# Second attention of a two-layer gated cross-attention kernel: VectorE applies both normalisations, GpSimd keeps the sum and the power

## The chip, the cores and the metric

One core of a Trainium2 chip. The time is that of one execution on the device in microseconds; the time of before is the median of three runs, 535.08 us (533.9 to 536.02). The engines are TensorE (PE in the profile; PEld is its weight load), VectorE (DVE), ScalarE (ACT), GpSimd (POOL) and SyncE (SP).

## The reference, cut to what matters

32 batches of 128 rows with 128 columns pass through two layers: a gated attention and a feed-forward part with chosen experts, then a second gated attention and a second feed-forward part. All is float32. What the change touches lies in the second layer:

```
def _layernorm(x, axis=-1, eps=1e-05):
    m = jnp.mean(x, axis=axis, keepdims=True)
    v = jnp.var(x, axis=axis, keepdims=True)
    return (x - m) / jnp.sqrt(v + eps)

x = x + tanh(g_xattn[1]) * _L1_xattn_ref(_layernorm(x), ctx, ctx, ...)   # 16 heads of 8, softmax over 77 keys
x = x + tanh(g_ffn[1]) * _L1_ffn_ref(_layernorm(x), tile_sigs, W, b)     # each row: one of 8 products, by argmax
```

So each batch is normalised twice in the second layer: once ahead of the queries (in the kernel xn2, from x2) and once ahead of the choice among eight maps (xn3, from x3).

## The kernel before, in words

The kernel has three stages: attend_0 and feed_forward_0 (up to about 230 us) and attend_1, the second attention with its feed-forward part. In attend_1 every engine has a fixed order of steps per turn, written out by hand and handed to `pipeline`: each step has a lag, and in turn i a step with lag l works on batch i - l. All tiles exist twice (u = 0 and 1). The engines meet only by semaphores. TensorE computes scores, transposes probabilities, weighs the values and multiplies by the eight maps; some TensorE, ScalarE and VectorE work of the first feed-forward part is spread over the first turns (`shared`).

The path of the first norm of a batch: GpSimd adds x2 (`stream`, L1684), VectorE takes its statistics (`stats2`, L1552 and L1555: mean and variance in mv2), GpSimd computes in `inv_std` four operations on one column each: variance plus epsilon (L1697), minus the mean (L1698), the power -1/2 (L1700) and the product of the last two, the shift (L1702). ScalarE applies scale and shift to x2 (`norm2`, L1488) and TensorE transposes xn2 (`norm_T`, L1316), as the last step of its turn. The second norm goes the same way: VectorE's `residual` (L1602, L1604, L1607), GpSimd's `inv_std` again, ScalarE's `norm3` (L1494), TensorE's `norm3_T` (L1391).

The orders around the change, by line in the code:

- TensorE, from one turn into the next: the second map product (L1409), queries (L1320), transposed probabilities (L1344), heads_T (L1370), picked_bias (L1425), scores (L1330, L1334), norm3_T (L1391, which also waits until VectorE's add_bias of the batch before has emptied the bank), probs_T(1) (L1344), mixed_T (L1375), norm_T (L1316); next turn: signature (L1395), weigh (L1358) and so on to the first map product (L1409).
- VectorE: choose (L1614 to L1621), bias(0) (L1564), maxima(0) (L1574), residual (L1602 to L1607), pick(0) (L1632), bias(1) (L1564), stats2, pick(1) (L1635), maxima(1) (L1574), add_bias (L1641), mix (L1590, L1592), subtract(1) (L1581).
- ScalarE: probabilities (L1482), norm2, the copies out of PSUM (norm3_T L1510, mixed_T, norm_T), the exponentials (L1472), heads, queries, norm3.
- GpSimd: inv_std of the first norm with lag 1, values (L1670), total (L1710, L1712, L1716), keys (L1659), with_bias (L1689), stream (L1684), inv_std of the second norm with lag 4.
- SyncE loads y and stores the result; the change doesn't touch it.

Behind the last batches TensorE, VectorE and GpSimd have orders of their own (`drain`), with small products that only keep TensorE busy (L1431).

Of the kernel before, what the change touches and what calls it, by code (L numbers as in the profile page):

```python
# [22 lines left out]
ALU = mybir.AluOpType  # L23
ACT = mybir.ActivationFunctionType
AX = mybir.AxisListType

B, S, D = 32, 128, 128
# [108 lines left out]
def wait(eng, sem, value):  # L136

    if isinstance(value, int) and value <= 0:
        return
    eng.wait_ge(sem, value)  # L140
# [1090 lines left out]
def attend_1(nc, sb, sem, sems, bank, out, m, f, units):  # L1231

    X, K1T, VF, power, ident = (m[k] for k in ("X", "K1T", "VF", "power", "ident"))
# [1 line left out]
    headmask, biasQ, padR, onesb, routed = (m[k] for k in ("headmask", "biasQ", "padR", "onesb", "routed"))  # L1235
    wq1, qscale, qbias, wo1, bo1 = (m[k] for k in ("wq1", "qscale", "qbias", "wo1", "bo1"))
    sgn, w2, b2, rankrow = (m[k] for k in ("sgn", "w2", "b2", "rankrow"))
    started, eps, minus = m["s_set"], m["eps"], m["minus"]
    two = range(2)
    x2 = [sb(f"x2{u}", [128, D]) for u in two]  # L1240
    x2b = [sb(f"x2b{u}", [128, D]) for u in two]
# [1 line left out]
    mv2 = [sb(f"mv2{u}", [128, 2]) for u in two]  # L1243
    v2e = [sb(f"v2e{u}", [128, 1]) for u in two]
    r2 = [sb(f"r2{u}", [128, 1]) for u in two]
    nm2 = [sb(f"nm2{u}", [128, 1]) for u in two]
    nb2 = [sb(f"nb2{u}", [128, 1]) for u in two]
    xn2 = [sb(f"xn2{u}", [128, D]) for u in two]
    xn2T = [sb(f"xn2T{u}", [128, S]) for u in two]
    QT = [sb(f"QT{u}", [128, S]) for u in two]  # L1250
# [17 lines left out]
    mv3 = [sb(f"mv3{u}", [128, 2]) for u in two]  # L1268
    v3e = [sb(f"v3e{u}", [128, 1]) for u in two]
    r3 = [sb(f"r3{u}", [128, 1]) for u in two]  # L1270
    nm3 = [sb(f"nm3{u}", [128, 1]) for u in two]
    nb3 = [sb(f"nb3{u}", [128, 1]) for u in two]
    xn3 = [sb(f"xn3{u}", [128, D]) for u in two]
    xn3T = [sb(f"xn3T{u}", [128, S]) for u in two]
    am = [sb(f"am{u}", [128, 4, T]) for u in two]
# [11 lines left out]
    bSS = m["banks"][:, 0:2, 0:HG * SK]  # L1287
    NHF = 2
    HH = NH // NHF
    s = sems("d", "set clear x2 x2b st2 mv2 v2 nb2 xn2 xT xTs q qs kb vp sc sb mx su lo ex pT pTs pv os oT "  # L1290
                  "rd ao aT aTs y x3 st3 mv3 v3 nb3 xn3 zT zTs sg am oh hT hTs f pk fb x3b s2 res")
    st_o = [sem(f"d_out{u}") for u in two]
    l_y = [sem(f"d_y{u}") for u in two]
    h = units["s"]
# [154 lines left out]
    def act_program(act):  # L1449
        def shared(place):  # L1450
            def stage(b, u):
                for n in range(*(ACT_SHARED.get((place, b), (0, 0)) if isinstance(b, int) else (0, 0))):
                    j, k = divmod(n, HC)
                    units["silu"](act, EARLY + j, k)
            return stage

        def norm_T(b, u):
            act.wait_ge(s["xT"], b + 1)
            wait(act, s["q"], b - 1)
            nc.scalar.activation(xn2T[u][:, :], bA[:, 0:128], ACT.Copy).then_inc(s["xTs"], 1)  # L1460

        def queries(b, u):
            act.wait_ge(s["q"], b + 1)
            wait(act, s["sc"], N * (b - 1))
            nc.scalar.activation(QT[u][:, :], bA[:, 0:128], ACT.Identity, bias=qbias[:, 0:1],
                                 scale=qscale[:, 0:1]).then_inc(s["qs"], 1)

        def exps(h):
            def stage(b, u):
                act.wait_ge(s["lo"], 1 * b + h + 1)  # L1470
                for head in range(h * HH, (h + 1) * HH):
                    last = nc.scalar.activation(SC[u][:, head, :], SC[u][:, head, :], ACT.Exp, bias=top[u][:, head:head + 1])  # L1472
                last.then_inc(s["ex"], 1)
            return stage

        def probs_T(n):
            def stage(b, u):
                half, end = divmod(n, 2)
                act.wait_ge(s["pT"], N * b + n + 1)
                wait(act, s["pv"], N * (b - 1) + 2 * half + 2)  # L1480
                k = slice(HG * S, BH * S) if end else slice(0, HG * S)
                nc.scalar.activation(PT[half][:, k], bP[end][:, 0:k.stop - k.start], ACT.Exp if half else ACT.Copy).then_inc(s["pTs"], 1)  # L1482
            return stage

        def norm2(b, u):
            act.wait_ge(s["nb2"], b + 1)
            wait(act, s["xT"], b - 1)
            nc.scalar.activation(xn2[u][:, :], x2[u][:, :], ACT.Identity, bias=nb2[u][:, 0:1],  # L1488
                                 scale=r2[u][:, 0:1]).then_inc(s["xn2"], 1)

        def norm3(b, u):
            act.wait_ge(s["nb3"], b + 1)
            wait(act, s["zT"], b - 1)
            nc.scalar.activation(xn3[u][:, :], x3[u][:, :], ACT.Identity, bias=nb3[u][:, 0:1],  # L1494
                                 scale=r3[u][:, 0:1]).then_inc(s["xn3"], 1)

        def heads(b, u):
            act.wait_ge(s["pv"], N * (b + 1))
            wait(act, s["oT"], b - 1)
            nc.scalar.activation(OS[u][:, :, :].rearrange("p c s -> p (c s)"), bO[:, 0:HALVES * S], ACT.Copy).then_inc(s["os"], 1)  # L1500

        def mixed_T(b, u):
            act.wait_ge(s["aT"], b + 1)
            wait(act, s["y"], b - 1)
            nc.scalar.activation(AOT[u][:, :], bB[:, 0:128], ACT.Copy).then_inc(s["aTs"], 1)

        def norm3_T(b, u):
            act.wait_ge(s["zT"], b + 1)
            wait(act, s["f"], 2 * (b - 1))
            nc.scalar.activation(xn3T[u][:, :], row_bank(b)[:, 0:128], ACT.Copy).then_inc(s["zTs"], 1)  # L1510

        def choice_T(b, u):
            act.wait_ge(s["hT"], b + 1)
            wait(act, s["fb"], b - 1)
            nc.scalar.activation(OHT[u][:, :], row_bank(b)[0:T, 0:128], ACT.Copy).then_inc(s["hTs"], 1)  # L1515

        pipeline(act, B, [
            (shared("pe0"), 0), (probs_T(0), 2), (shared("norm2"), 0), (norm2, 0), (norm3_T, 4),
            (probs_T(1), 2), (mixed_T, 3), (shared("xTs"), 0), (norm_T, 0), (probs_T(2), 2), (choice_T, 4),
            (probs_T(3), 2), (exps(0), 1), (heads, 2), (shared("qs"), 0), (queries, 0), (norm3, 3)])  # L1520

    def clear(dve):
        for u in two:
# [9 lines left out]
    def dve_program(dve):  # L1533
# [14 lines left out]
        def stats2(b, u):  # L1548
            apart(dve, started)
            dve.wait_ge(s["x2"], b + 1)  # L1550
            wait(dve, s["nb2"], b - 1)
            nc.vector.bn_stats(st2[u][:, :], x2[u][:, :]).then_inc(s["st2"], 1)  # L1552
            apart(dve, started)
            dve.wait_ge(s["st2"], b + 1)
            nc.vector.bn_aggr(mv2[u][:, :], st2[u][:, :]).then_inc(s["mv2"], 1)  # L1555

        def bias(h):
            def stage(b, u):
# [37 lines left out]
        def residual(b, u):  # L1596
            dve.wait_ge(s["y"], b + 1)
            dve.wait_ge(s["x2b"], b + 1)
            wait(dve, s["x3b"], b - 1)
            wait(dve, s["nb3"], b - 1)  # L1600
            wait(dve, s["xn3"], b - 1)
            nc.vector.tensor_tensor(x3[u][:, :], bB[:, 0:128], x2b[u][:, :], ALU.add).then_inc(s["x3"], 1)  # L1602
            dve.wait_ge(s["x3"], b + 1)
            nc.vector.bn_stats(st3[u][:, :], x3[u][:, :]).then_inc(s["st3"], 1)  # L1604
            apart(dve, started)
            dve.wait_ge(s["st3"], b + 1)
            nc.vector.bn_aggr(mv3[u][:, :], st3[u][:, :]).then_inc(s["mv3"], 1)  # L1607
# [30 lines left out]
        def add_bias(b, u):  # L1638
# [2 lines left out]
            nc.vector.scalar_tensor_tensor(out=x3b[u][:, :], in0=choice_bank(b)[:, 0:128], scalar=dead[:, bass.ds(b, 1)],  # L1641
                                           in1=x3[u][:, :], op0=ALU.add, op1=ALU.add).then_inc(s["x3b"], 1)

        drain = {B + 2: [(choose, 5), (residual, 4), (pick(0), 5), (mix, 3), (pick(1), 5), (add_bias, 5)],
                 B + 3: [(residual, 4), (choose, 5), (pick(0), 5)],
                 B + 4: [(choose, 5), (pick(1), 6), (add_bias, 6), (pick(0), 5), (pick(1), 5), (add_bias, 5)]}
        pipeline(dve, B, [
            (choose, 5), (shared("bias0"), 0), (bias(0), 2), (shared("max0"), 0), (maxima(0), 2),
            (residual, 4), (pick(0), 5), (shared("bias2"), 0), (bias(1), 2),
            (shared("stats2"), 0), (stats2, 0), (pick(1), 5), (shared("max1"), 0), (maxima(1), 2),  # L1650
            (add_bias, 5), (shared("mix"), 0), (mix, 3), (shared("sub1"), 0), (subtract(1), 2)], drain=drain)

    def pool_program(pool):
        pool.wait_ge(s["set"], 1)
# [34 lines left out]
            nc.gpsimd.tensor_tensor(x2b[u][:, :], x2[u][:, :], bo1[:, :], ALU.add).then_inc(s["x2b"], 1)  # L1689

        def inv_std(x):
            mv, ve, nm, r, nb, ready, mid, shift, used = x

            def stage(b, u):
                pool.wait_ge(s[ready], b + 1)
                wait(pool, s[used], b - 1)
                nc.gpsimd.tensor_tensor(ve[u][:, :], mv[u][:, 1:2], eps[:, :], ALU.add).then_inc(s[mid], 1)  # L1697
                nc.gpsimd.tensor_tensor(nm[u][:, :], mv[u][:, 0:1], minus[:, :], ALU.mult).then_inc(s[mid], 1)  # L1698
                pool.wait_ge(s[mid], 3 * b + 2)
                nc.gpsimd.tensor_tensor(r[u][:, :], ve[u][:, :], power[:, 0:1], ALU.pow).then_inc(s[mid], 1)  # L1700
                pool.wait_ge(s[mid], 3 * b + 3)
                nc.gpsimd.tensor_tensor(nb[u][:, :], nm[u][:, :], r[u][:, :], ALU.mult).then_inc(s[shift], 1)  # L1702
            return stage

        inv2 = inv_std((mv2, v2e, nm2, r2, nb2, "mv2", "v2", "nb2", "xn2"))
        inv3 = inv_std((mv3, v3e, nm3, r3, nb3, "mv3", "v3", "nb3", "xn3"))

        def total(b, u):
            pool.wait_ge(s["pk"], 2 * b + 2)
# [71 lines left out]
```

## Time and profile before

| what | value |
|---|---|
| median of three runs | 535.08 us |
| the profiled execution | 537.64 us |
| its span | 535.8 us |
| TensorE busy | 487.5 us (91%) |
| VectorE busy | 386.4 us (72%) |
| GpSimd busy | 345.1 us (64%) |
| ScalarE busy | 297.6 us (56%) |
| chain that ended last | TensorE 48%, VectorE 1%, GpSimd 1% |

Busy shares are averages over stages that have different limits. The ends of matmuls are modelled, so a TensorE that is shown as busy may wait for a short time all the same. The idle time ahead of an operation stands in brackets behind it, with what ended it.

### The profile page before, as it was taken

What the parts mean: (1) busy time and instruction counts of PE and PEld (TensorE: products, weight loads), DVE (VectorE), ACT (ScalarE), POOL (GpSimd) and SP (SyncE); (2) the same over time, 40 slices, a digit from 0 to 9 for tenths busy, and PEclk for the clock granted to TensorE, in tenths of its full rate; (3) what the DMA queues carried; (4) which work ended last, traced back from release to release, by engine and by line L of the source; (5) the groups of instructions that cost most, each with busy time, mean ns of one, the idle gap of its engine ahead of it and who ended that gap; (6) DMA issues with size and microseconds to landing.
All of it is one profiled execution on the core that took longest, in us unless ns stands there. A gap on an engine that the chain in (4) does not pass through costs nothing.

```text
span 535.8 us, 12410 instructions
## 1 busy us (share of the span) xinstructions
PE 487.5 (91%) x3395; PEld 305.5 (57%) x3395; DVE 386.4 (72%) x1178; ACT 297.6 (56%) x979; POOL 345.1 (64%) x813
## 2 busy tenths in 40 slices
PE   6958986887799999979999999999999999999993
PEld 5947875454455566556655556555555555556541
DVE  3879999571533334335899999999999999999852
ACT  3645665400125555425776766767667676766620
POOL 5554687875004555544678878788787878878542
PEclk9988798878799999996999999999999999999998
DMA  8875440022104422210000000000000000000000
GB/s 229 160 106 152 112 140 21 26 61 60 35 10 120 114 76 74 57 39 10 7 16 12 21 15 18 21 12 21 11 23 21 12 22 11 21 17 7 10 6 15
DMA packets 33923, 25.77 MB, mean 48 GB/s; under 512 B 8104, under 2 KB 31280, under 8 KB 33824
## 3 DMA queue, kind: packets, MB, share of 16 engines
q1 hardware_dynamic: 30864, 19.48, 15.1%
q0 software_dynamic: 2272, 4.67, 2.8%
q10 hardware_dynamic: 720, 0.83, 0.6%
q8 instruction: 29, 0.48, 0.4%
q14 instruction: 38, 0.31, 0.2%
HBM read 16.89 MB, written 8.39 MB: 47 GB/s over the span
## 4 chain that ended last, share of the span: by engine, by line
PE 48%; DVE 1%; POOL 1%; issue 1%; POOLq 0%; ACT 0%; DVEq 0%
PE bank L1409 12%; PE bank L1358 8%; PE bank L1344 8%; PE bank L1334 6%; PE bank L1425 2%; PE bank L1395 2%; PE bank L1330 2%; PE bank L1391 1%; PE bank L1375 1%; PE bank L1379 1%; PE bank L1370 1%; PE bank L1320 1%; PE bank L1414 1%; PE bank L1316 1%; PE bank L1431 1%
## 5 line engine op out<-in xcount | busy, mean ns | idle before, releaser
L1014 POOL DMA_INDIRECT routed<-ys,to x39 | 37.3, 957 | 63.1 <-DVE ys L1219 39.8
L1472 ACT ACTIVATE wgu<-wgu,top 128x77 f32<-128x77 f32 x256 | 67.4, 347 | 15.2 <-DVE top L1574 15.2
L1409 PE MATMUL bank<-w,xn3T 128*128 128x512 f32 x128 | 71.7, 644 | 0.0
L1482 ACT ACTIVATE PRT<-bank 128x512 f32<-128x512 f32 (+1 forms) x128 | 54.5, 426 | 29.7 <-PE bank L1344 29.1
L1344 PE MATMUL bank<-cst,wgu 128*128 128x128 f32 x320 | 60.1, 286 | 0.3 <-ACT wgu L1472 0.3
L1564 DVE TENSOR_TENSOR wgu<-bank,biasQ 128x616 f32<-128x616 f32 x64 | 50.8, 794 | 9.5 <-PE bank L1334 7.7
L1358 PE MATMUL bank<-PRT,VP 128*32 128x128 f32 x1024 | 54.5, 285 | 0.1
L1574 DVE TENSOR_REDUCE top<-wgu 128x8 f32<-128x616 f32 x64 | 50.2, 785 | 1.1
L1334 PE MATMUL bank<-KB,QT 32*128 32x308 f32 x256 | 50.2, 433 | 0.0
L1214 DVE TENSOR_TENSOR hid<-actg,bank 128x256 f32<-128x256 f32 x39 | 16.4, 421 | 42.5 <-issue 21.3
L1344 PEld LDWEIGHTS bank<-cst,wgu 128*128 128x128 f32 x320 | 37.7, 142 | 14.8 <-issue 13.6
L1710 POOL TENSOR_TENSOR wgu<-V 128x256 f32<-128x256 f32 x32 | 37.8, 1181 | 6.5 <-DVE V L1635 6.5
L1080 PE MATMUL bank<-wgu,xsT 128*128 x78 | 40.8, 605 | 0.4 <-ACT xsT L1122 0.4
L875 POOL DMA_INDIRECT sorted_x<-XN,slot x32 | 32.4, 1011 | 8.5 <-issue 8.3
L1670 POOL TENSOR_TENSOR VP<-XN,cst 128x64 f32<-128x64 f32 x128 | 36.6, 317 | 0.0
L1358 PEld LDWEIGHTS bank<-PRT,VP 128*32 128x32 f32 x1024 | 20.1, 108 | 24.1 <-issue 19.1
L1689 POOL TENSOR_TENSOR x2b<-x,rows 128x128 f32<-128x128 f32 x32 | 14.5, 454 | 24.3 <-DVE x L1602 24.3
L1039 ACT ACTIVATE sg<-bank 128x512 f32<-128x512 f32 x12 | 7.1, 596 | 39.1 <-PE bank L1022 26.1
L1096 PE MATMUL bank<-wdn,hidT 128*128 x156 | 26.0, 289 | 1.1 <-ACT hidT L1132 1.1
L1409 PEld LDWEIGHTS bank<-w,xn3T 128*128 128x128 f32 x128 | 19.1, 188 | 13.3 <-ACT OHT L1515 6.9
L1581 DVE TENSOR_TENSOR wgu<-wgu,top 128x616 f32<-128x616 f32 x32 | 26.3, 820 | 0.0
L1127 ACT ACTIVATE actg<-bank 128x256 f32<-128x256 f32 x39 | 15.0, 383 | 20.4 <-PE bank L1080 19.9
(230 smaller groups left out, 1271.4 us busy)
## 6 DMA issues: line engine op xcount, KB each, us to landing
xs<-sorted_x SPq DMA_DIRECT2D x39, 64.5 KB
wgu<-in_wgu SPq DMA_DIRECT2D x4, 512.0 KB
y<-routed SPq DMA_DIRECT2D x32, 64.0 KB, 1.8
out<-res SPq DMA_DIRECT2D x32, 64.0 KB, 1.7
ctxT<-in_ctxT SPq DMA_DIRECT2D x16, 77.0 KB, 3.4
mask<-in_mask SPq DMA_DIRECT2D x16, 77.0 KB, 3.9
wdn<-in_wdn SPq DMA_DIRECT2D x2, 512.0 KB
X<-in_x SPq DMA_DIRECT2D x1, 768.0 KB, 5.4
```

The costliest lines, as they stand in the source:

```text
L1014: nc.gpsimd.indirect_dma_start(routed, bass.IndirectOffsetOnAxis(ap=to[:, t:t + 1], axis=0), ys[t % WAYS][:, :], None).then_inc(st_y[t % W ...
L1080: nc.tensor.matmul(bH[t % 2][:, :], xsT[t % 2][:, :], wgu[:, bass.ds(experts[t], 1), :], start=True, stop=True).then_inc(e["h"], 1)
L1334: nc.tensor.matmul(bS[i][:, 0:HG * SK], QT[u][rows, :], KB[u][rows, :, :], start=False, stop=True).then_inc(s["sc"], 1)
L1344: last = nc.tensor.transpose(bP[end][:, i * 128:i * 128 + 128], SB[u][:, c, :], ident)
L1358: last = nc.tensor.matmul(bO[32 * j:32 * j + 32, half * S:half * S + S], VP[u][:, half, j, end, :, :].rearrange("p t r -> p (t r)"), PT[ha ...
L1409: nc.tensor.matmul(map_bank(b, k)[:, :], xn3T[u][:, :], w2[:, k * HT:(k + 1) * HT, :], start=True, stop=True).then_inc(s["f"], 1)
L1472: last = nc.scalar.activation(SC[u][:, head, :], SC[u][:, head, :], ACT.Exp, bias=top[u][:, head:head + 1])
L1482: nc.scalar.activation(PT[half][:, k], bP[end][:, 0:k.stop - k.start], ACT.Exp if half else ACT.Copy).then_inc(s["pTs"], 1)
L1564: nc.vector.tensor_tensor(half(SC[u][:, k, :]), bSS.rearrange("p c (h k) -> p c h k", h=HG), half(biasQ[:, k, :]), ALU.add).then_inc(s["sb ...
L1574: nc.vector.tensor_reduce(top[u][:, k], SC[u][:, k, :], AX.X, ALU.max, negate=(h == 0)).then_inc(s["mx" if h else "lo"], 1)
L1670: last = nc.gpsimd.tensor_tensor(VP[u][:, c, :, end, :, 0:HD], VF[:, first:first + HG, bass.ds(b, 1), :].to_broadcast([128, HG, 2, HD]), o ...
L1710: nc.gpsimd.tensor_tensor(sum2[u][:, :, :], picked[u][:, 0:2, :], picked[u][:, 2:4, :], ALU.add).then_inc(s["s2"], 1)
```

## The change

GpSimd's `inv_std` is left with two operations, the sum and the power. The tiles for the negated mean and the shift go. The normalisation is one VectorE operation, (x - mean) * r, for each norm; ScalarE's norm2 and norm3 go. In VectorE's order norm3 stands behind pick(1) and norm2 behind mix, ahead of the subtraction; in the drain norm3 stands behind mix, and one turn later behind pick(0).

```diff
-            (shared("pe0"), 0), (probs_T(0), 2), (shared("norm2"), 0), (norm2, 0), (norm3_T, 4),
+            (shared("pe0"), 0), (probs_T(0), 2), (shared("norm2"), 0), (norm3_T, 4),
             (probs_T(1), 2), (mixed_T, 3), (shared("xTs"), 0), (norm_T, 0), (probs_T(2), 2), (choice_T, 4),
-            (probs_T(3), 2), (exps(0), 1), (heads, 2), (shared("qs"), 0), (queries, 0), (norm3, 3)])
+            (probs_T(3), 2), (exps(0), 1), (heads, 2), (shared("qs"), 0), (queries, 0)])
...
+        def norm2(b, u):
+            dve.wait_ge(s["r2"], b + 1)
+            wait(dve, s["xT"], b - 1)
+            nc.vector.tensor_scalar(xn2[u][:, :], x2[u][:, :], mv2[u][:, 0:1], r2[u][:, 0:1], ALU.subtract,
+                                    ALU.mult).then_inc(s["xn2"], 1)
+
+        def norm3(b, u):
+            dve.wait_ge(s["r3"], b + 1)
+            wait(dve, s["zT"], b - 1)
+            nc.vector.tensor_scalar(xn3[u][:, :], x3[u][:, :], mv3[u][:, 0:1], r3[u][:, 0:1], ALU.subtract,
+                                    ALU.mult).then_inc(s["xn3"], 1)
...
             wait(dve, s["x3b"], b - 1)
-            wait(dve, s["nb3"], b - 1)
             wait(dve, s["xn3"], b - 1)
...
-        drain = {B + 2: [(choose, 5), (residual, 4), (pick(0), 5), (mix, 3), (pick(1), 5), (add_bias, 5)],
-                 B + 3: [(residual, 4), (choose, 5), (pick(0), 5)],
+        drain = {B + 2: [(choose, 5), (residual, 4), (pick(0), 5), (mix, 3), (norm3, 4), (pick(1), 5), (add_bias, 5)],
+                 B + 3: [(residual, 4), (choose, 5), (pick(0), 5), (norm3, 4)],
...
-            (shared("stats2"), 0), (stats2, 0), (pick(1), 5), (shared("max1"), 0), (maxima(1), 2),
-            (add_bias, 5), (shared("mix"), 0), (mix, 3), (shared("sub1"), 0), (subtract(1), 2)], drain=drain)
+            (shared("stats2"), 0), (stats2, 0), (pick(1), 5), (norm3, 4), (shared("max1"), 0), (maxima(1), 2),
+            (add_bias, 5), (shared("mix"), 0), (mix, 3), (norm2, 0), (shared("sub1"), 0), (subtract(1), 2)], drain=drain)
...
                 nc.gpsimd.tensor_tensor(ve[u][:, :], mv[u][:, 1:2], eps[:, :], ALU.add).then_inc(s[mid], 1)
-                nc.gpsimd.tensor_tensor(nm[u][:, :], mv[u][:, 0:1], minus[:, :], ALU.mult).then_inc(s[mid], 1)
-                pool.wait_ge(s[mid], 3 * b + 2)
-                nc.gpsimd.tensor_tensor(r[u][:, :], ve[u][:, :], power[:, 0:1], ALU.pow).then_inc(s[mid], 1)
-                pool.wait_ge(s[mid], 3 * b + 3)
-                nc.gpsimd.tensor_tensor(nb[u][:, :], nm[u][:, :], r[u][:, :], ALU.mult).then_inc(s[shift], 1)
+                pool.wait_ge(s[mid], b + 1)
+                nc.gpsimd.tensor_tensor(r[u][:, :], ve[u][:, :], power[:, 0:1], ALU.pow).then_inc(s[done], 1)
```

## Rows read from the trace of the kernel before

**Rows 1.** Stretches: length, each engine's busy us (instructions), TensorE's granted clock, DMA

```profile
core 0: us, PE busy (x) PEld busy (x) DVE busy (x) ACT busy (x) POOL busy (x), PEclk, DMA share, GB/s
240.00:250.00 10.00, 9.98 (x39) 6.75 (x38) 4.82 (x11) 5.35 (x15) 4.50 (x15) 0.53 0.05 14
...
300.00:340.00 40.00, 40.00 (x343) 22.61 (x342) 37.01 (x89) 28.26 (x95) 31.99 (x87) 1.00 0.06 18
```

**Rows 2.** Timeline of one loop: start us, us, engine, line, operation

```profile
345.86 1.13 PE L1409 MATMUL bank<-w,xn3T 128*128 128x512 f32 x2
...
347.02 0.19 POOL L1697 TENSOR_TENSOR v2e<-mv,eps 128x1 f32<-128x1 f32 x1
347.03 0.74 DVE L1635 COPY_PREDICATED V<-OH,bank 128x512 f32<-128x512 uint32 x1
...
347.66 0.78 DVE L1574 TENSOR_REDUCE top<-wgu 128x8 f32<-128x616 f32 x1
347.82 0.18 PEld L1425 LDWEIGHTS bank<-b,OHT 8*128 8x128 f32 x1 [0.19 <-DVE V L1635]
...
348.20 1.07 POOL L1670 TENSOR_TENSOR VP<-XN,cst 128x64 f32<-128x64 f32 x4
...
348.35 0.34 DVE L1641 SCALAR_TENSOR_TENSOR x3b<-bank,dead,x 128x128 f32<-128x128 f32 x1
...
348.88 0.14 PEld L1391 LDWEIGHTS bank<-cst,xn 128*128 128x128 f32 x1 [0.42 <-issue]
...
348.89 0.29 DVE L1592 TENSOR_TENSOR AO<-bank,rden 128x128 f32<-128x128 f32 x1
...
349.10 0.82 DVE L1581 TENSOR_TENSOR wgu<-wgu,top 128x616 f32<-128x616 f32 x1
349.22 1.29 POOL L1710 TENSOR_TENSOR wgu<-V 128x256 f32<-128x256 f32 x1
...
349.25 0.28 ACT L1510 ACTIVATE xn3T<-bank 128x128 f32<-128x128 f32 x1 [0.30 <-PE bank L1391]
...
349.58 0.30 PEld L1395 LDWEIGHTS bank<-wc,xn3T 128*128 128x128 f32 x2
...
350.01 0.17 DVE L1614 TENSOR_REDUCE am<-bank 128x1 f32<-128x8 f32 x1
```

**Rows 3.** Timeline: the first pick(1), and the last one before the drain

```profile
270.94 0.74 DVE L1635 COPY_PREDICATED V<-OH,bank 128x512 f32<-128x512 uint32 x1
...
507.88 0.73 DVE L1635 COPY_PREDICATED V<-OH,bank 128x512 f32<-128x512 uint32 x1 [0.57 <-PE bank L1409]
```

**Rows 4.** Timeline of the first turn: TensorE's first transpose of xn2

```profile
238.51 0.14 PEld L1316 LDWEIGHTS bank<-cst,xn 128*128 128x128 f32 x1 [2.58 <-ACT xn L1488]
```

**Rows 5.** Groups by line, 240 to 500 us: busy us, mean ns, idle before

```profile
L1700 POOL TENSOR_TENSOR r<-v2e,power 128x1 f32<-128x1 f32 x31 | 17.0, 548 | 2.4
...
L1488 ACT ACTIVATE xn<-x,nb,r 128x128 f32<-128x128 f32 x31 | 15.1, 486 | 1.1 <-POOL nb L1702 1.0
...
L1698 POOL TENSOR_TENSOR nm<-mv,minus 128x1 f32<-128x1 f32 x60 | 11.4, 191 | 0.0
```

**Rows 6.** Timeline of VectorE in the first stage

```profile
17.03 0.47 DVE L751 TENSOR_SCALAR rows<-rows,tg 128x128 f32<-128x128 f32 x2
```

**Rows 7.** Timeline: VectorE's L1621 beside GpSimd and without it, GpSimd's L1710 alone

```profile
350.59 0.45 POOL L1712 TENSOR_TENSOR wgu<-wgu 128x128 f32<-128x128 f32 x1
350.67 0.40 DVE L1621 TENSOR_SCALAR OH<-am 128x8 f32<-128x8 f32 x1
...
508.69 0.72 POOL L1710 TENSOR_TENSOR wgu<-V 128x256 f32<-128x256 f32 x1 [1.75 <-DVE V L1635]
...
511.44 0.23 DVE L1621 TENSOR_SCALAR OH<-am 128x8 f32<-128x8 f32 x1
```

**Rows 8.** Timeline of the last two norm turns

```profile
516.09 0.14 PEld L1391 LDWEIGHTS bank<-cst,xn 128*128 128x128 f32 x1
...
521.56 0.69 DVE L1632 TENSOR_TENSOR V<-bank,OH 128x512 f32<-128x512 f32 x1 [1.85 <-PE bank L1409]
...
521.95 0.27 PE L1391 MATMUL bank<-cst,xn 128*128 128x128 f32 x1
```

More of the change, by code:

```diff
@@ L1237, in attend_1 @@
     sgn, w2, b2, rankrow = (m[k] for k in ("sgn", "w2", "b2", "rankrow"))
-    started, eps, minus = m["s_set"], m["eps"], m["minus"]
+    started, eps = m["s_set"], m["eps"]
     two = range(2)
@@ L1245, in attend_1 @@
     r2 = [sb(f"r2{u}", [128, 1]) for u in two]
-    nm2 = [sb(f"nm2{u}", [128, 1]) for u in two]
-    nb2 = [sb(f"nb2{u}", [128, 1]) for u in two]
     xn2 = [sb(f"xn2{u}", [128, D]) for u in two]
@@ L1270, in attend_1 @@
     r3 = [sb(f"r3{u}", [128, 1]) for u in two]
-    nm3 = [sb(f"nm3{u}", [128, 1]) for u in two]
-    nb3 = [sb(f"nb3{u}", [128, 1]) for u in two]
     xn3 = [sb(f"xn3{u}", [128, D]) for u in two]
@@ L1289, in attend_1 @@
     HH = NH // NHF
-    s = sems("d", "set clear x2 x2b st2 mv2 v2 nb2 xn2 xT xTs q qs kb vp sc sb mx su lo ex pT pTs pv os oT "
-                  "rd ao aT aTs y x3 st3 mv3 v3 nb3 xn3 zT zTs sg am oh hT hTs f pk fb x3b s2 res")
+    s = sems("d", "set clear x2 x2b st2 mv2 v2 r2 xn2 xT xTs q qs kb vp sc sb mx su lo ex pT pTs pv os oT "
+                  "rd ao aT aTs y x3 st3 mv3 v3 r3 xn3 zT zTs sg am oh hT hTs f pk fb x3b s2 res")
     st_o = [sem(f"d_out{u}") for u in two]
@@ L1483, in probs_T @@
             return stage
[L1485 to L1495, printed above, removed]
         def heads(b, u):
@@ L1550, in stats2 @@
             dve.wait_ge(s["x2"], b + 1)
-            wait(dve, s["nb2"], b - 1)
+            wait(dve, s["xn2"], b - 1)
             nc.vector.bn_stats(st2[u][:, :], x2[u][:, :]).then_inc(s["st2"], 1)
@@ L1691, in inv_std @@
         def inv_std(x):
-            mv, ve, nm, r, nb, ready, mid, shift, used = x
+            mv, ve, r, ready, mid, done, used = x
             def stage(b, u):
@@ L1697, in stage @@
                 nc.gpsimd.tensor_tensor(ve[u][:, :], mv[u][:, 1:2], eps[:, :], ALU.add).then_inc(s[mid], 1)
-                nc.gpsimd.tensor_tensor(nm[u][:, :], mv[u][:, 0:1], minus[:, :], ALU.mult).then_inc(s[mid], 1)
-                pool.wait_ge(s[mid], 3 * b + 2)
-                nc.gpsimd.tensor_tensor(r[u][:, :], ve[u][:, :], power[:, 0:1], ALU.pow).then_inc(s[mid], 1)
-                pool.wait_ge(s[mid], 3 * b + 3)
-                nc.gpsimd.tensor_tensor(nb[u][:, :], nm[u][:, :], r[u][:, :], ALU.mult).then_inc(s[shift], 1)
-            return stage
-        inv2 = inv_std((mv2, v2e, nm2, r2, nb2, "mv2", "v2", "nb2", "xn2"))
-        inv3 = inv_std((mv3, v3e, nm3, r3, nb3, "mv3", "v3", "nb3", "xn3"))
+                pool.wait_ge(s[mid], b + 1)
+                nc.gpsimd.tensor_tensor(r[u][:, :], ve[u][:, :], power[:, 0:1], ALU.pow).then_inc(s[done], 1)
+            return stage
+        inv2 = inv_std((mv2, v2e, r2, "mv2", "v2", "r2", "xn2"))
+        inv3 = inv_std((mv3, v3e, r3, "mv3", "v3", "r3", "xn3"))
         def total(b, u):
```

## Prediction

> **What bounds the kernel now.** I first read the busy time of each engine stage by stage. In the second attention (from 260 us to about 508 us) TensorE is recorded as busy for all of its time at a granted clock of 1.00, VectorE for 92%, GpSimd for 80%, ScalarE for 71% [rows 1]. TensorE's ends are modelled, so this alone doesn't say who waits for whom. For that I read the instructions of one loop in order of time [rows 2]; the loop repeats 28 times, every 8.46 us (VectorE's L1635 starts at 270.94 us the first time and at 507.88 us the last time before the drain [rows 3]).
>
> The reader is to see a circle in it. TensorE's second map product L1409 ends at 345.86 + 1.13 = 346.99; VectorE's L1635 starts at 347.03 and ends at 347.77; TensorE's L1425 sits idle for it and starts at 347.82, 0.05 later; the score products follow and then the transpose L1391 at 348.88; ScalarE copies it out (L1510, 349.25 to 349.53); TensorE's L1395 starts at 349.58; and from there TensorE goes without a gap to the next L1409, which ends 8.456 us after the last one. So two small waits of TensorE per loop (before L1425 and before L1395) lie on the circle. VectorE is nearly full as well: it idles for 3.0 of 40 us, 0.63 us a loop [rows 1], and part of that is the signal from one of its own operations to the next. One real piece of slack is seen at L1614: it starts at 350.01, where L1581's end at 349.92 would let it start at 349.84, since neighbours without a wait overlap by 0.08. I take VectorE's slack as 0.4 us a loop. The normalised rows that ScalarE makes are not on the circle: TensorE waits for them in the first turn, 2.58 us [rows 4], and in the loop the rows name no wait for them.
>
> **What goes.** Two ScalarE operations of 0.49 us a loop (L1488, and L1494 like it), and on GpSimd two 0.19 us operations for each of the two norms (L1698, and L1702 like it) [rows 5], 0.76 us a loop. Neither engine is on the circle, so by itself this gives nothing in the loop. GpSimd does come earlier: the power L1700 waits only for L1697, 0.14 us less, and L1702's slot behind it goes.
>
> **What comes.** Two TENSOR_SCALAR of 128x128 a loop on VectorE, both operands' columns in SBUF. The nearest rows are L751, the same shape with one column operand: two in 0.47 us, so 0.28 each (if they overlap by 0.08, as VectorE's neighbours do) and 0.20 from start to start [rows 6]. Below, the 128x8 one of L1621 takes 0.23 when undisturbed; above, 0.40 when disturbed [rows 7]. I take 0.28 and 0.20.
>
> First op (norm3, behind L1635): it would start at 347.66, where L1574 starts now [rows 2]. Its column r3 is there: GpSimd is already at the other norm by then (L1697 at 347.02), and the wait added with it costs nothing. L1574, L1641 and L1592 move by 0.20; behind it are queued the maxima, the added bias and the mix. L1641 then ends at 348.35 + 0.34 + 0.20 = 348.89. TensorE's L1391 waits for this (it reuses the bank), so with 0.05 for the signal it starts at 348.94 in place of 348.88: +0.06. Through ScalarE's copy, L1395 gets the same +0.06.
>
> Second op (norm2, behind L1592, ahead of L1581): start 349.10 + 0.20 = 349.30, alone until 349.58, plus 0.05, so that TensorE's norm_T starts at 349.63. The weight load of L1395 starts with the matmul in front of it, so L1395 goes from 349.58 to 349.63: +0.05. Behind this op are queued L1581, the subtraction that the next turn's transposes need, and L1614; VectorE's own order puts L1614 at 349.50 + 0.82 - 0.08 = 350.24, 0.23 later than now, of which the rest of its slack takes the part that TensorE is not late itself.
>
> **Who holds the port.** The rows show a collision: VectorE's TENSOR_SCALAR L1621 takes 0.40 us when GpSimd's L1712 runs (started at 350.59, ends at 351.04) and 0.23 when GpSimd is idle [rows 7]. It ends 0.03 after the GpSimd operation, so it gets through about 0.20 before that operation's recorded end. The reverse: GpSimd's L1710 takes 0.72 alone [rows 7] and 1.29 beside VectorE's L1581 [rows 2], as if it started 0.13 before L1581's end. Now GpSimd's timeline after the change: L1697 at 347.02 to 347.21, after a 0.08 gap (as between L1710's end and L1712 in [rows 2, 7]) the power of 0.55 us [rows 5], to 347.84, the values (L1670) from about 347.81 (norm3, ending at 347.94, lets them in then), L1710 1.02 later as now, 348.83 to 349.55. So norm2 at 349.30 finds L1710 running, gets through at 349.35 and ends at 349.63: 0.05 more, +0.10 on L1395. If the signal from L1641 takes 0.1 rather than 0.05, that path gives +0.11 as well. I take +0.12 for a loop, because two paths and a moving neighbour have to be met, and keep 0.05 and 0.30 as ends. The Trainium skill (SBUF — State Buffer, "Who interferes with whom") speaks against the change: a VectorE operation in a two-port mode and a GpSimd operation exclude each other, the second "fully blocks" until the first ends, and `tensor_scalar` between SBUF tiles is one that can enter such a mode. The trace agrees that they collide (0.40 against 0.23 us), but shows release a little before the recorded end; what full blocking would give is the first rival.
>
> **Beginning and end.** In the first turn TensorE idles 2.58 us for xn [rows 4]. The new path saves 0.14 at the power, 0.19 + 0.08 for L1702 and 0.2 between ScalarE's 0.49 and VectorE's 0.28: 0.6, and I allow 0.1 for later turns of the start: -0.7 us. In the drain norm3 stands behind VectorE's picks and mixes. In the last norm turn L1632 runs from 521.56 to 522.25, norm3 follows until 522.45, so L1391's product comes at 522.50 in place of 521.95: +0.55 on the last batch's path. In the turn before, norm3 stands behind the mix, whose last operation runs just as L1391 starts now (516.09) [rows 8]: its remaining 0.3, plus norm3's 0.20 to 0.28, +0.5. The turn before that gets the 0.20 by which norm3 moves the rest: together +1.3 us.
>
> **Sum.** 28 x 0.12 = 3.4, -0.7, +1.3: +4.0 us. The profiled execution took 537.64 us with a span of 535.8; it would become 541.6. The median of the runs is 535.08, 2.6 below it; I carry the same +4.0 over: 539.1 us. A difference under 0.5% (2.7 us) can't be told from none here.
>
> **Rivals.** (A) Full blocking: norm2 starts only when L1710 has ended, so 349.55 + 0.28 + 0.05 = 349.88, +0.30 a loop, 8.4 + 0.6 = +9.0, 544.1 us. If GpSimd does not come earlier either (L1710 at 349.22, as now [rows 2]), it ends at 349.94 when let through first, and L1395 comes at 350.0 to 350.27: +0.4 to +0.7, 547 to 555 us. For it: TensorE has no other work to do at this place, since its order is fixed. Against: the 0.03 us of L1621. Chance 0.20. By the Trainium skill (SBUF — State Buffer, "Who interferes with whom") this would be the case, and 544.1 us its time.
>
> (B) Absorbed: the two waits of TensorE leave enough room, the ops cost 0.05 or less a loop, and only beginning and end remain: 1.4 + 0.6 or less, 535.7 to 537.1 us. For it: each of my terms is a few hundredths of a us, the grain of the rows; VectorE has some 0.4 us of slack against 0.40 added. Against: L1641's signal and norm2 both lie in the narrow stretch between L1425 and L1395. Chance 0.27.
>
> (C) Faster: the clock. TensorE idles for 2.58 us before the first transpose [rows 4], and from 240 to 250 us its granted clock averages 0.53, nearly all at the lower level of 1.2 GHz, while it is busy for 9.98 of the 10 us [rows 1]; at 2.4 GHz that work would take some 4.5 us less. If the 0.6 us shorter idle time leaves the clock at 1.00, this comes back: with (B) it makes 535.1 + 0.6 - 4.5 = 531.2 us, with my own loop 534.6. It decides only if the loop's cost is below some 0.04 us. Against: 2.0 of the 2.58 us of idle time are left. Chance 0.11, 0.08 of it faster by over 0.5%.
>
> **Numbers.** My forecast (538 to 542) has 0.42. Slower by over 0.5%: 0.42 + 0.20, less 0.01 at its lower edge: 0.61. Within: 0.27 + 0.03 + 0.01 = 0.31. Faster: 0.08. The range runs from 534.5 (in (C), with my loop) to 547 (the lower end of the late-GpSimd case in (A)); some 0.08 lie below it and 0.07 above it.
>
> **What would show it.** The loop should be 8.55 to 8.60 us; L1391 should name VectorE's add_bias and norm_T VectorE's norm2 as what ended its idle time; norm2 should take 0.28 to 0.35 us and end within 0.1 us of L1710's end, norm3 0.28; L1621 should be shorter than 0.40, as GpSimd's adds come earlier. A norm2 over 0.5 us speaks for (A); a loop of 8.46 to 8.50 for (B); a clock of 1.00 from 240 to 250 us for (C). I am wrong if TensorE's waits have moved to another place, or if a TENSOR_SCALAR with two columns costs well over 0.28 us undisturbed.

## The result and the profile after

| | before | after |
|---|---|---|
| median beside each other on one chip (10 runs each) | 535.17 us (531.45 to 544.16) | 545.9 us (541.67 to 548.59) |
| the profiled execution, its span | 537.64, 535.8 us | 544.27, 542.5 us |
| one loop of the second attention (mean of 28) | 8.462 us | 8.692 us |
| VectorE, ScalarE, GpSimd busy | 386.4, 297.6, 345.1 us | 397.6, 279.7, 324.9 us |

The changed kernel is slower: ratio 1.0196, 95% interval 1.016 to 1.0233, that is +8.6 to +12.5 us. The ratio leaves out executions in a second, slower state in which the same kernel sometimes runs, so it isn't quite that of the medians. The forecast was +4.0.

The stretches of the profiled executions, marked by VectorE's first statistics of x2 and by pick(1), say where. A second profiled execution of each kernel (e10 and e11 below) stands behind the first:

| stretch | before | after | difference |
|---|---|---|---|
| up to the first stats2 | 236.02, 235.07 | 233.08, 234.42 | -2.9, -0.7 |
| to the first pick(1) | 34.92, 36.13 | 36.53, 36.57 | +1.6, +0.4 |
| 28 loops | 236.94, 236.94 | 243.39, 243.51 | +6.5, +6.6 |
| to the last pick(1) | 19.26, 19.26 | 20.76, 20.77 | +1.5, +1.5 |
| to the end of the span | 8.7, 8.7 | 8.7, 8.7 | 0 |

From the first stats2 on, the change costs 9.6 and 8.6 us. The first row belongs to stages that the change leaves alone; over all profiled executions here it lay between 230.7 and 238.4 us, so it moves single runs by several us, and the medians have to average it out. (The five executions of kernels with both norms on VectorE lie at 230.7 to 234.4, the other eight at 233.8 to 238.4. Why is not known.) The loop is the term to explain.

Which engine the loop is built on has not changed. The stretches of after (columns as in [rows 1], which they answer to):

```profile
240.00:250.00 10.00, 8.12 (x59) 4.35 (x57) 5.87 (x12) 6.23 (x18) 3.86 (x9) 0.73 0.05 15
300.00:340.00 40.00, 39.39 (x334) 22.03 (x326) 37.08 (x95) 25.34 (x86) 27.88 (x63) 1.00 0.06 18
```

TensorE is busy for 39.39 of 40 us, VectorE for 37.08: VectorE's busy share is that of before, because with its two more operations the loop has become longer too. One loop of after in order of time, in answer to [rows 2] (start us, us, engine, line, operation; pick(1) is now L1630, add_bias L1636, mix L1588, subtract L1577, norm3 L1550, norm2 L1544, and TensorE's L1421, L1387, L1312, L1391, L1354 are the former L1425, L1391, L1316, L1395, L1358):

```profile
346.74 1.13 PE L1405 MATMUL bank<-w,xn3T 128*128 128x512 f32 x2
...
347.91 0.73 DVE L1630 COPY_PREDICATED V<-OH,bank 128x512 f32<-128x512 uint32 x1
...
348.54 0.33 DVE L1550 TENSOR_SCALAR xn<-x,mv,r 128x128 f32<-128x128 f32 x1
...
348.79 0.78 DVE L1570 TENSOR_REDUCE top<-wgu 128x8 f32<-128x616 f32 x1
...
349.49 0.34 DVE L1636 SCALAR_TENSOR_TENSOR x3b<-bank,dead,x 128x128 f32<-128x128 f32 x1
...
349.76 0.73 POOL L1702 TENSOR_TENSOR wgu<-V 128x256 f32<-128x256 f32 x1
...
349.94 0.14 PEld L1387 LDWEIGHTS bank<-cst,xn 128*128 128x128 f32 x1 [0.60 <-issue]
...
350.03 0.29 DVE L1588 TENSOR_TENSOR AO<-bank,rden 128x128 f32<-128x128 f32 x1
...
350.24 0.34 DVE L1544 TENSOR_SCALAR xn<-x,mv,r 128x128 f32<-128x128 f32 x1
350.31 0.28 ACT L1494 ACTIVATE xn3T<-bank 128x128 f32<-128x128 f32 x1 [1.15 <-PE bank L1387]
...
350.49 0.80 DVE L1577 TENSOR_TENSOR wgu<-wgu,top 128x616 f32<-128x616 f32 x1
...
350.63 0.14 PEld L1312 LDWEIGHTS bank<-cst,xn 128*128 128x128 f32 x1
...
350.80 0.29 PE L1391 MATMUL bank<-wc,xn3T 128*128 128x8 f32 x2
...
351.01 0.43 PE L1354 MATMUL bank<-PRT,VP 128*32 128x128 f32 x8
```

The reader is to count all of this from pick(1)'s start, 347.91 (before: 347.03). Norm3 starts at 0.63 and the maxima at 0.88 instead of 0.63: a push of 0.25. TensorE's L1387 comes at 2.03 (before 1.85), 0.11 after add_bias has ended. Norm2 runs from 2.33 to 2.67; TensorE's norm_T follows at 2.72 (its matmul stood at 2.37), the signature product L1391 0.17 behind that, at 2.89 (before 2.55), and the weighing at 3.10 (before 2.87). That last +0.23 is the loop's +0.23. ScalarE's L1494 ends at 2.68 (before 2.50): a second path of nearly the same length.

A third path runs through VectorE's own order. The subtraction, behind both norms, ends at 3.38 (before 2.89), and TensorE's next transposes wait for it:

```profile
350.26 0.42 PEld L1344 LDWEIGHTS bank<-cst,wgu 128*128 128x128 f32 x4 [0.20 <-issue]
```

```profile
351.37 0.42 PEld L1340 LDWEIGHTS bank<-cst,wgu 128*128 128x128 f32 x4 [0.20 <-DVE wgu L1577]
```

The first line is of before (at 3.23), the second of after (at 3.46). The profile names the subtraction, which came last of what they wait for. But the transposes stand 0.36 behind the weighing in both kernels, and where they clearly wait for the subtraction (e1 and e4 below) they follow its end by 0.05, which would be 3.43 here. So by these rows the weighing decides and the subtraction is only 0.03 short of it. No run separates the two in the changed kernel.

One more thing is seen: norm2 runs beside GpSimd's L1702 (349.76 to 350.49) for its first 0.25 us and still takes 0.34 us, as long as it takes alone (e5 and e6 below). It ends 0.09 after the addition.

The end, in answer to [rows 8]: VectorE's norm3 in the last two norm turns, and TensorE's transposes, which now name it:

```profile
521.65 0.34 DVE L1550 TENSOR_SCALAR xn<-x,mv,r 128x128 f32<-128x128 f32 x1
...
528.13 0.34 DVE L1550 TENSOR_SCALAR xn<-x,mv,r 128x128 f32<-128x128 f32 x1
```

```profile
522.04 0.14 PEld L1387 LDWEIGHTS bank<-cst,xn 128*128 128x128 f32 x1 [0.71 <-DVE xn L1550]
528.52 0.14 PEld L1387 LDWEIGHTS bank<-cst,xn 128*128 128x128 f32 x1 [0.90 <-DVE xn L1550]
```

### The profile page after: what moved, and what is told of

Read it like the earlier page. It is cut to its first block, busy times and chain, and to the rows that moved or that the text cites. A ratio compares the mean times of both kernels' runs of the same rounds, so it can differ in the third digit from the quotient of the medians.

```text
span 542.5 us, 12282 instructions
## 1 busy us (share of the span) xinstructions
PE 485.9 (90%) x3395; PEld 304.8 (56%) x3395; DVE 397.6 (73%) x1242; ACT 279.7 (52%) x915; POOL 324.9 (60%) x685
## 4 chain that ended last, share of the span: by engine, by line
PE 52%; DVE 18%; issue 13%; POOL 6%; DMA 5%; ACT 1%; SPq 1%; another core or an unknown queue 1%; DVEq 0%; POOLq 0%
PE bank L1405 12%; PE bank L1354 8%; PE bank L1340 6%; PE bank L1330 3%; PE bank L1080 3%; DVE top L1570 2%; POOL routed L1014 2%; DMA mask<-in_mask 2%; DMA xs<-sorted_x 2%; DVE xn L1550 2%; DVE x3b L1636 2%; PE bank L1387 2%; PE bank L1371 2%; PE bank L1096 2%; POOL sorted_x L875 2%
## 5 line engine op out<-in xcount | busy, mean ns | idle before, releaser
L1340 PE MATMUL bank<-cst,wgu 128*128 128x128 f32 x320 | 61.3, 290 | 2.6 <-ACT wgu L1468 2.2
L1354 PE MATMUL bank<-PRT,VP 128*32 128x128 f32 x1024 | 55.4, 289 | 0.0
L1665 POOL TENSOR_TENSOR VP<-XN,cst 128x64 f32<-128x64 f32 x128 | 35.4, 307 | 0.2 <-PE bank L1354 0.2
L1354 PEld LDWEIGHTS bank<-PRT,VP 128*32 128x32 f32 x1024 | 20.3, 109 | 24.8 <-issue 20.0
L1704 POOL TENSOR_TENSOR wgu<-wgu 128x128 f32<-128x128 f32 x32 | 30.2, 945 | 2.5
L1494 ACT ACTIVATE xn3T<-bank 128x128 f32<-128x128 f32 x32 | 8.9, 278 | 39.1 <-PE bank L1387 39.1
L1702 POOL TENSOR_TENSOR wgu<-V 128x256 f32<-128x256 f32 x32 | 23.2, 724 | 8.1 <-DVE V L1630 8.1
L1577 DVE TENSOR_TENSOR wgu<-wgu,top 128x616 f32<-128x616 f32 x32 | 26.3, 823 | 0.0
```

What stands on the lines that cost most here:

```text
L1340: last = nc.tensor.transpose(bP[end][:, i * 128:i * 128 + 128], SB[u][:, c, :], ident)
L1354: last = nc.tensor.matmul(bO[32 * j:32 * j + 32, half * S:half * S + S], VP[u][:, half, j, end, :, :].rearrange("p t r -> p (t r)"), PT[ha ...
```

## The experiments

Two theories stood against each other at first. **Push**: each added operation delays what is queued behind it on VectorE. **Hold**: norm2 runs into GpSimd's 128x256 addition (the total) and is kept waiting. The loop time and the places of single operations come from the profiled execution; the ratios, where a row has one, from the timed runs.

**e1 and e2: one norm alone.** e1 moves only norm3 to VectorE, e2 only norm2; the other stays on ScalarE with GpSimd's four operations.

```diff
e1, from before
-            (shared("stats2"), 0), (stats2, 0), (pick(1), 5), (shared("max1"), 0), (maxima(1), 2),
+            (shared("stats2"), 0), (stats2, 0), (pick(1), 5), (norm3, 4), (shared("max1"), 0), (maxima(1), 2),
e2, from before
-            (add_bias, 5), (shared("mix"), 0), (mix, 3), (shared("sub1"), 0), (subtract(1), 2)], drain=drain)
+            (add_bias, 5), (shared("mix"), 0), (mix, 3), (norm2, 0), (shared("sub1"), 0), (subtract(1), 2)], drain=drain)
```

> Only the second norm of a batch (xn3) moves to VectorE; the first stays with GpSimd's four operations and ScalarE. The loop was 8.46 us before the change and is 8.69 after it. Queue theory (VectorE's norm3 pushes add_bias by 0.25 us, TensorE's norm3_T waits for add_bias, and the rest of the circle follows): a loop of 8.62 to 8.68, nearly the whole loss, and norm3_T starts 2.0 us after pick(1). Theory that VectorE is simply full (each operation costs its own share): 8.57. Theory that norm2 is the cost (xn2 late for norm_T, or held by GpSimd): 8.46 to 8.50.

> Only the first norm (xn2) moves to VectorE; norm3 stays with GpSimd and ScalarE. Queue theory: add_bias is not pushed, norm_T comes at 349.5 on the clock of the loop shown, just ahead of L1395, so the loop is 8.46 to 8.53 us. Theory that VectorE is full: 8.57. Theory that norm2 is the cost: 8.62 to 8.69. In the first turn norm2 should run beside GpSimd's keys and take about 0.7 us, as in the changed kernel, if the port is what held it there.

Both came out dearer than the push theory allows; e2's 8.640 lies where the theory that norm2 is the cost has it. e1: loop 8.909 us, 550.32 us, ratio 1.0285 (1.0231 to 1.0339): one norm alone costs more than both. (Its profiled execution took 555.72 us, with a low TensorE clock near its end too, so only its loop is used.) Its trace (GpSimd's total, VectorE's subtraction and TensorE's next transposes of one loop):

```profile
409.55 0.73 POOL L1721 TENSOR_TENSOR wgu<-V 128x256 f32<-128x256 f32 x1
409.63 1.30 DVE L1581 TENSOR_TENSOR wgu<-wgu,top 128x616 f32<-128x616 f32 x1
...
410.98 0.42 PEld L1344 LDWEIGHTS bank<-cst,wgu 128*128 128x128 f32 x4 [0.47 <-DVE wgu L1581]
```

The subtraction takes 1.30 us in place of 0.82 [rows 2], because now GpSimd's addition starts 0.08 us before it. Before the change it was the other way round: the subtraction started at 349.10, the addition at 349.22, and the addition took the 1.29 us. Who starts first goes at full speed or nearly (0.82 against 0.79 us in e7, where the total is held back); the other waits. TensorE idles 0.47 us for the subtraction, and its transposes stand 3.69 behind pick(1) instead of 3.23: that 0.46 is the loop's +0.45. The Trainium skill (SBUF — State Buffer, "Who interferes with whom") says that a VectorE instruction with two SBUF inputs contends with a GpSimd one that reads SBUF, and that the order of issue decides who is blocked. These two rows agree.

e2: loop 8.640, 541.45 us, ratio 1.0102 (1.0054 to 1.0149). Here norm2 itself is held (one loop: total, norm2, norm_T):

```profile
408.39 0.73 POOL L1722 TENSOR_TENSOR wgu<-V 128x256 f32<-128x256 f32 x1
...
408.64 0.55 DVE L1554 TENSOR_SCALAR xn<-x,mv,r 128x128 f32<-128x128 f32 x1
...
409.25 0.14 PEld L1316 LDWEIGHTS bank<-cst,xn 128*128 128x128 f32 x1 [0.33 <-DVE xn L1554]
```

It takes 0.55 us, ends 0.07 after the addition, and TensorE's norm_T names it as what it waited for. It starts 0.26 us earlier than in the changed kernel, as no norm3 pushes it, and so meets more of the addition. In the first turn norm2 took 0.73 us beside GpSimd's keys, as expected.

**e3: norm3 ahead of pick(1).** If norm3's push of add_bias were all, taking it from between the two should give the loop back.

```diff
-            (shared("stats2"), 0), (stats2, 0), (pick(1), 5), (norm3, 4), (shared("max1"), 0), (maxima(1), 2),
+            (shared("stats2"), 0), (stats2, 0), (norm3, 4), (pick(1), 5), (shared("max1"), 0), (maxima(1), 2),
```

> The changed kernel with norm3 one place earlier in the loop, ahead of pick(1), where VectorE waited for TensorE's second map product. Queue theory: pick(1) comes about 0.1 us later than TensorE allows, add_bias keeps its distance to pick(1), so the loop is 8.55 to 8.62 us. Theory that VectorE is full: still 8.69. Total: 1 to 4 us under the changed kernel.

Missed: loop 8.678, nearly that of the changed kernel (544.69 us, ratio 1.0177, 1.0124 to 1.023). Add_bias is back in its place (1.32 to 1.66 after pick(1)), but norm2, from 2.06, is held as in e2 (0.50 us), and pick(1) itself comes 0.13 us after the map product rather than 0.04.

**e4: spare operations.** The kernel before keeps its norms on ScalarE; VectorE gets two TENSOR_SCALAR of the same form on spare tiles, where the change puts norm3 and norm2. Their results aren't used, so this is only their cost as VectorE's load.

```diff
+        def spare(k):
+            def stage(b, u):
+                nc.vector.tensor_scalar(junk[2 * k + u][:, :], junk[4][:, :], minus[:, 0:1], eps[:, 0:1], ALU.subtract,
+                                        ALU.mult)
+            return stage
```

> The kernel before, with two more VectorE operations of the same kind and shape in the places of norm3 and norm2, from a zero tile into tiles that nobody reads; ScalarE still makes xn2 and xn3. Queue theory: the time in VectorE's queue is what costs, so add_bias is pushed all the same: 8.62 to 8.66 us, a few hundredths under the changed kernel as norm_T doesn't wait. Theory that the loss is in the data path (xn2 or xn3 ready too late): 8.46 to 8.50.

Missed again, upwards: the loops take 9.05 us; two of 10.5 us, around one of which TensorE's granted clock is 0.84 over 11 us, lift the mean to 9.14. The four executions took 549.43 to 565.63 us, so only the 9.05 is used. The second spare operation starts 0.09 behind GpSimd's addition and takes 0.73, so the subtraction starts 2.97 after pick(1), 0.64 later than in e1. TensorE's transposes behind it stand at 3.82 instead of 3.23, +0.59, as the loop. With no norm on it, this is pure hold and push:

```profile
409.39 0.72 POOL L1719 TENSOR_TENSOR wgu<-V 128x256 f32<-128x256 f32 x1
409.48 0.73 DVE L1562 TENSOR_SCALAR junk<-junk,minus,eps 128x128 f32<-128x128 f32 x1
...
410.12 0.79 DVE L1590 TENSOR_TENSOR wgu<-wgu,top 128x616 f32<-128x616 f32 x1
...
410.97 0.59 PEld L1345 LDWEIGHTS bank<-cst,wgu 128*128 128x128 f32 x4 [0.61 <-DVE wgu L1590]
```

So the hold is real and has two forms (it lands on the TENSOR_SCALAR, or on the subtraction), and neither seems to be in the changed kernel. The next four kernels separate them.

**e5 to e8: the total held back.** One added wait lets GpSimd's total start only when the subtraction has ended (L1723 then names VectorE's L1581 as what it waited for). It goes into e2 (e5), the changed kernel (e6), e1 (e7) and the kernel before (e8).

```diff
+            pool.wait_ge(s["su"], min(b + 4, B))
```

> norm2 alone on VectorE, and GpSimd starts the sum of the picked rows (total) only after VectorE's subtraction of the same turn, so that it is idle when norm2 runs. New theory (two delays side by side, of which the later one counts: GpSimd's 128x256 add holds norm2, and norm3 pushes add_bias): norm2 takes 0.34 in place of 0.55 us and the loop is 8.46 to 8.50, against 8.64 without the hold. Queue theory alone: the port has no part in it, the loop stays at 8.64.

> The changed kernel with GpSimd's total behind the subtraction. New theory: norm2 already starts near the end of that add (it takes 0.34 us), and norm3's push of 0.25 us remains, so the loop hardly moves: 8.64 to 8.69 us. If the port alone were the cause of the change's loss, the loop would fall to 8.50.

> norm3 alone on VectorE, with GpSimd's total behind the subtraction. With the total in its place the subtraction took 1.30 us and the loop 8.91. New theory: the subtraction is back at 0.79 us, and what is left is norm3's push of add_bias, 8.60 to 8.66 us. If the push costs nothing by itself: 8.46.

> The kernel before with GpSimd's total behind the subtraction and nothing else: shows what that wait does by itself. New theory: the circle of before doesn't pass through GpSimd, so 8.46 us. If GpSimd's later total makes it late for the next turn: over 8.50.

| kernel | loop without the wait | with it | what the wait took away |
|---|---|---|---|
| before (e8) | 8.462 | 8.460 | nothing |
| norm2 alone (e2, e5) | 8.640 | 8.466 | norm2 0.55 to 0.34 us |
| norm3 alone (e1, e7) | 8.909 | 8.635 | the subtraction 1.30 to 0.79 us |
| both, the change (e6) | 8.692 | 8.694 | nothing |

All four came out as expected, e6 at the upper edge (8.694 for 8.64 to 8.69). A VectorE that is simply full would charge for each operation alike; without the hold norm2 costs nothing and norm3 0.17. In e5 the whole cost of norm2 is gone (534.37 us beside 534.43, ratio 1.0007, 0.9968 to 1.0045). Its norm2, norm_T and total:

```profile
407.97 0.34 DVE L1554 TENSOR_SCALAR xn<-x,mv,r 128x128 f32<-128x128 f32 x1
...
408.36 0.14 PEld L1316 LDWEIGHTS bank<-cst,xn 128*128 128x128 f32 x1
...
409.16 0.73 POOL L1723 TENSOR_TENSOR wgu<-V 128x256 f32<-128x256 f32 x1 [1.43 <-DVE wgu L1581]
```

In e6 nothing is won in the loop, although it is the same wait: in the changed kernel the hold is not what costs. The timed ratio of e6, 1.0176 (1.0068 to 1.0284), is too wide to say more than the loop does. e7 shows norm3 alone, free of holds: +0.17 us a loop. The single executions of e7 and e8 took 550.81 and 539.47 us; e7's has TensorE's clock at a mean of 0.83 from 515 to 525 us, so only its loop is used.

**e9: norm3 ahead of pick(1), and the total held back** (the changed kernel with e3's edit and the added wait, which is for the subtraction's end, not its beginning). If push and hold are the whole story, norm2 becomes free and only pick(1)'s 0.09 is left.

> The changed kernel with norm3 put ahead of pick(1) and GpSimd's total held until the subtraction has begun. Theory (push and hold): in e3 norm3 no longer stands between pick(1) and add_bias, but norm2, which then starts at 2.06 after pick(1), runs into GpSimd's 128x256 addition and takes 0.50 us. Without that addition norm2 should take 0.33 to 0.35 us and end at about 2.40; pick(1) itself may start some 0.1 later after the map product, so the loop should be 8.54 to 8.58 us, 3 us less over 28 loops than in e3. Rival (norm3's push alone counts and it is the same wherever norm3 stands): norm2 is undisturbed, and the loop still 8.64 to 8.70.

Loop 8.547: hit, and the rival's 8.64 to 8.70 is out. Norm2 and norm_T of one loop; norm2 is undisturbed and comes in time:

```profile
404.98 0.34 DVE L1544 TENSOR_SCALAR xn<-x,mv,r 128x128 f32<-128x128 f32 x1
...
405.37 0.14 PEld L1312 LDWEIGHTS bank<-cst,xn 128*128 128x128 f32 x1
```

In time: 540.47 us (4 runs) beside 534.27, ratio 1.0164 (1.0094 to 1.0234). By the 28 loops e9 is 3.7 us shorter than e3 (239.31 against 242.97 us); the timed ratios of e3 and e9 overlap and don't show it. That remains open.

**e10 and e11: the changed kernel and the one before once more**, for the beginning.

> The changed kernel once more, for the stretch from the first stats2 to the first pick(1), which took 36.5 us in it and 34.9 in the kernel before. Theory: this stretch varies by some 2 us from run to run with the place where the clock is low, so it should come out anywhere from 34.5 to 37.5 us, while the loop repeats at 8.69 and the stretch from the 28th pick(1) to the last at 20.7. Rival (the change makes the beginning dearer by 1.6 us): 36.3 to 36.8 us again.

> The kernel before once more, for the same stretch. Theory (it varies from run to run): anywhere from 34.5 to 37.5 us, with a loop of 8.46. Rival: 34.7 to 35.1 us again, as in the first profile of it.

The kernel before took 36.13 us for this stretch instead of 34.92, outside the rival's 34.7 to 35.1; the changed one 36.57, which both would allow. The stretches of e11 (columns as in [rows 1]) show what differed:

```profile
240.00:250.00 10.00, 8.11 (x51) 5.02 (x48) 6.77 (x13) 6.63 (x18) 6.75 (x19) 0.85 0.03 7
250.00:260.00 10.00, 10.00 (x80) 6.28 (x78) 4.43 (x10) 5.42 (x18) 2.75 (x9) 0.64 0.03 9
```

The granted clock was at 1.2 GHz for a share of these stretches: a mean of 0.85 is 3.0 us of 10 at half speed, 0.64 is 7.2 us, together 10.2 us. In [rows 1] the first stretch has 0.53, 9.4 us. So the low clock came some 6 us earlier in that execution and fell on other work. The after's own rows, with 0.73 above and e10's 0.81 and 0.68, look like e11. Of the +1.6 us at the beginning, 1.2 go with this, and 0.4 are left. e6, whose beginning is that of the changed kernel, had its low clock early, as [rows 1], and took 35.21 us, 0.3 over the 34.92. No run fixes the clock, so this is a comparison of like with like and not a test. Over all profiled executions the stretch took 34.6 (e2, low clock for 6.9 us) to 39.4 us (e1, for 17 us).

## Why the prediction was right or wrong

The direction, the places in the loop and the end were right; the size was not: +4.0 forecast, 9.1 measured in the profiles from the first stats2 on (the mean of 9.6 and 8.6) and 10.5 by the ratio of the timed runs. **The step that failed is the loop's term**, "I take +0.12 for a loop": it measured 0.23, which makes 6.5 us in place of 3.4. The mechanism was norm3's push and norm2 behind it, as argued; the operation, the signal and TensorE's order behind norm_T were put too low, and only the hold too high:

- *The operation.* "I take 0.28 and 0.20". Measured 0.33 to 0.34 and 0.25. The row taken, L751, has one operand column and one arithmetic step where the norm has two of each; which of them makes the 0.05 us was not tried. This shifts norm2 and ends it later: at 2.67 in place of the 2.55 forecast without a hold and 2.60 with it.
- *The signal from add_bias.* "0.05 for the signal": it was 0.11. I had written 0.1 as the other value and did not price it with the larger push. The profile does not name add_bias here, as the prediction had it as a sign, but "issue". The wait shows in the comparison: L1387 (L1391) stands at 2.04 in all kernels whose add_bias ends at 1.92 or 1.93 (after, e1, e4, e6, e7) and at 1.85 or 1.86 in all where it ends at 1.65 to 1.67 (before, e2, e3, e5, e8, e9). So it was +0.18 instead of +0.06, and by e7, which has this path alone, it costs +0.17 a loop. By itself it is above what I took for everything together.
- *TensorE's order behind norm_T.* "The weight load of L1395 starts with the matmul in front of it": true where norm_T isn't the last to come. Where it is, the signature's product started 0.17 behind norm_T's load and the weighing 0.38 behind. From forecast 2.65 for norm_T, with the 0.32 that lie between signature and weighing before, I had 2.97 for the weighing (+0.10); it was 3.10. That norm_T waits for norm2 is named in e2 and e3 (0.33 and 0.28 us idle); in the changed kernel no wait is named, and only the 0.05 between norm2's end and norm_T speaks for it.
- *The subtraction.* The prediction moves it by both norms and gives it no price beyond VectorE's slack. It moved by 0.49, and TensorE's transposes behind it had 0.29 to spare: +0.20 by itself, hidden behind the +0.23 of the weighing. It alone is what costs in e1 and e4.
- *The port.* Forecast: norm2 meets GpSimd's total, costs 0.05, and may end up to 0.1 after it. The trace of after has them beside each other and norm2 undisturbed, and e6 shows no gain without it: no cost. The reading of L1621 [rows 7], that release comes before the recorded end, held: in e2 norm2 ends 0.07 after the addition, as if its own 0.34 had started 0.27 before that one's end. What the prediction did not see is that this depends on norm3 pushing norm2 late enough. With norm2 at 2.07 the hold is +0.18 a loop (e2). The two costs do not add, since norm3's push takes norm2 out of the hold. L1621 got shorter, 0.31 for 0.40 us, as the prediction had it.
- *The beginning.* "-0.7": wrong. TensorE's first transpose came 2.31 us after the statistics, where it took 2.49 before, a gain of 0.18 and not 0.6: VectorE's first norm2 took 0.72 us, since it starts as GpSimd, having just delivered the power, starts its keys. The whole stretch came out at +0.3 to +0.4 like for like, +1.6 in the first pair of traces. Where those 0.4 arise was not tried.
- *The end.* +1.3 forecast, +1.5 measured; both transposes name norm3, for which the forecast has them wait.

**The rivals.** (A) gave 544.1 us, nearer to the median than my forecast, but for a reason that the changed kernel refutes: norm2 is not blocked there (0.34 us; e6). That its number came nearer is luck. A hold is real in e1, e2, e3 and e4, but not up to the recorded end as (A) has it: norm2 ends 0.07 after the addition in e2, where (A) has 0.28, and the subtraction of e1, alone 0.79 us, ends 0.65 after it. Here the measurement decides. (B) is out by the loop, yet e5 is this case for norm2 alone: absorbed without a trace when nothing holds it. (C) is out: worked out as above, the low clock lasts 10.2 us before (0.53, then 0.96 from 250 to 260 us) and after (0.73, then 0.76), and TensorE's idle time ahead of the first transpose got shorter by 0.2 us only.

The 9.1 of the profiles lies inside the interval of the timed runs, 8.6 to 12.5. But the whole spans of the two pairs of profiles differ by 6.7 and 7.9 us only, because the stages ahead of the change were shorter in both profiles of the changed kernel. So some us between single profiles and timed runs stay unexplained; the loop and the end, 8.0 us together, repeat.

## What to carry to other kernels

Work moved off an engine that the loop doesn't wait for onto one that the loop's circle passes through is paid for by its place in that engine's order, not by its length: with GpSimd's total held back, the same 0.34 us operation costs nothing behind mix (e5), 0.17 us in front of add_bias (e7) and 0.09 in front of pick(1) (e9). Price it by following each thing queued behind it to its consumer, with the larger of the signal times that the rows allow, and take the operation's time from a row with the same operands.

When an operation moves by a tenth of a microsecond, look again at which of VectorE and GpSimd now starts first: a port conflict that was harmless on GpSimd (1.29 us, nobody waiting) lands on VectorE (1.30 us) in the loop's circle. To test for it, hold the GpSimd operation back by a wait, which cost the loop of the kernel before nothing (e8), and read the loop from the trace. Single executions of one kernel spread over 1 to 2%, while the loop repeats to 0.01 us.

## What the runs showed of the hardware that was not expected

- A two-input VectorE TENSOR_TENSOR (128x616) takes 1.30 us instead of 0.79 if a GpSimd addition started 0.08 us before it (e1), and the GpSimd addition of 128x256 takes 1.29 instead of 0.72 if the subtraction started 0.12 us before [rows 2].
- A VectorE TENSOR_SCALAR of 128x128 that starts 0.09, 0.25 and 0.30 us behind such an addition takes 0.73, 0.55 and 0.50 us, ending 0.07 to 0.10 behind it (e4, e2, e3); starting 0.48 behind it, it takes its 0.34 and ends 0.09 behind it (after).
- TENSOR_SCALAR of 128x128 in float32 with two operand columns: 0.33 to 0.34 us, and 0.25 from its start to that of the next; the first-stage form with one column took 0.47 for two [rows 6].
